# Four image buffers and six row slots in the closing stage of a hybrid attention kernel

## The edit

The row slots become six in place of four, the image buffers four in place of two, with one counter for each image buffer. Both divide the 24 chunks. The token buffers and the PSUM tiles stay two.

```diff
-        SLOTS = 4
+        SLOTS = 6
+        IMGS = 4
...
-        img = sb("oimg", [P, 2, KT, W])
+        img = sb("oimg", [P, IMGS, KT, W])
...
-        stored = [sem(f"o_stored{i}") for i in range(2)]
+        stored = [sem(f"o_stored{i}") for i in range(IMGS)]
...
-            for i in range(2):
-                sp.wait_ge(stored[i], 1 + CHUNKS // 2 * 16)
+            for i in range(IMGS):
+                sp.wait_ge(stored[i], 1 + CHUNKS // IMGS * 16)
...
-                    act.wait_ge(stored[i], 1 + (b * (NC // 2) + c // 2) * 16)
+                    at = n % IMGS
+                    act.wait_ge(stored[at], 1 + n // IMGS * 16)
                     for k in range(KT):
                         act.wait_ge(tok_mm, 1 + KT + n * KT + k + 1)
-                        nc.scalar.activation(img[:, i, k], ps[i][k][:, 0:W], ACT.Identity).then_inc(img_done, 1)
+                        nc.scalar.activation(img[:, at, k], ps[i][k][:, 0:W], ACT.Identity).then_inc(img_done, 1)
                     act.wait_ge(img_done, 1 + KT + (n + 1) * KT)
-                    act.dma_start(out[b:b + 1, :, c * W:(c + 1) * W].rearrange("a (k p) n -> p (a k) n", p=P), img[:, i]
-                                  ).then_inc(stored[i], 16)
+                    act.dma_start(out[b:b + 1, :, c * W:(c + 1) * W].rearrange("a (k p) n -> p (a k) n", p=P), img[:, at]
+                                  ).then_inc(stored[at], 16)
```

## The computation

```python
t = _to_tokens(x)
t = t + _L1_attn_ref(_ln_t(t), K, temperature, bias)
# inside the experts: y_tok = ybuf[idx, pos_g] * (prb * kept)[:, None]
#                     y = nan_to_num(y, nan=0.0, posinf=1e4, neginf=-1e4)
t = t + _L1_ffn_ref(_ln_t(t), gate_w, gate_b, w1, b1, w2, b2)
x = _from_tokens(t, x)          # (B, N, C) -> (B, C, H, W)
```

## Baseline

| what | value |
|---|---|
| time before, median of 3 runs | 2876.44 us (2869.53 to 2882.14) |
| profiled execution, its own time | 2878.45 us |
| its span | 2876.7 us |
| PE, DVE, ACT busy in the span | 93%, 79%, 58% |
| row loads in the stage | 24 x 384 KB, median 4.5 us from issue to landing |
| image stores in the stage | 24 x 384 KB, median 4.3 us from issue to landing |

### One profiled run, no edit

The page is one execution under the profiler, slowest core; times in us unless marked ns, Lnnn a source line. Parts: engine busy times, 40 slices in busy tenths (PEclk is TensorE's granted clock), DMA queues, the critical chain, the costliest instruction groups (busy, mean ns, idle before and its releaser), DMA issues. The chain is left out here.

```text
span 2876.7 us, 48238 instructions
## 1 busy us (share of the span) xinstructions
PE 2679.3 (93%) x17373; PEld 1687.1 (59%) x17373; DVE 2280.2 (79%) x3132; ACT 1674.0 (58%) x1883; POOL 524.7 (18%) x342
## 2 busy tenths in 40 slices
PE   6876999999999999999999998799998699999994
PEld 6775444444444444444444444476665599999993
DVE  6653899998999989999999998466766587778864
ACT  4554888887888878888888886344442122222222
POOL 2332011111011111111111111112234122211210
PEclk9998999999999999999999999898997799999995
DMA  6896231431523314224224110754332322322218
GB/s 240 298 294 229 55 89 43 91 75 23 109 57 76 89 44 98 68 51 87 69 55 89 43 43 25 244 182 124 113 110 66 98 77 77 90 79 74 76 39 265
DMA packets 185439, 298.77 MB, mean 104 GB/s; under 512 B 21080, under 2 KB 156448, under 8 KB 181088
## 3 DMA queue, kind: packets, MB, share of 16 engines
q1 hardware_dynamic: 170591, 264.48, 33.9%
q0 software_dynamic: 8064, 21.54, 2.4%
q10 hardware_dynamic: 6528, 9.44, 0.9%
HBM read 166.95 MB, written 119.02 MB: 99 GB/s over the span
## 5 line engine op out<-in xcount | busy, mean ns | idle before, releaser
L751 ACT ACTIVATE aprobs<-ass 128x1440 f32<-128x1440 f32 (+1 forms) x960 | 1217.3, 1322 | 299.4 <-PE ass L811 296.0
L682 DVE TENSOR_TENSOR asums<-asums,aprobs 128x1920 f32<-128x1920 f32 (+1 forms) x400 | 875.9, 2244 | 57.7 <-ACT aprobs L751 57.6
L2387 ACT ACTIVATE erelu<-eph,eb 128x480 f32<-128x480 f32 x192 | 127.0, 661 | 431.9 <-PE eph L2496 425.2
L626 POOL TENSOR_TENSOR ao<-ao,arden 128x480 f32<-128x480 f32 (+1 forms) x40 | 108.0, 2700 | 1303.6 <-DVE arden L688 1303.6
L825 PE MATMUL aso<-aprobs,v_first 128*32 128x480 f32 (+1 forms) x2880 | 329.4, 560 | 0.0
L825 PE MATMUL aso<-aprobs,av 128*32 128x480 f32 (+1 forms) x2880 | 328.0, 558 | 0.0
L2509 PE MATMUL epy<-ew,ehid 128*120 128x256 f32 x2304 | 275.6, 280 | 0.2 <-DVE ehid L2399 0.2
L2509 PEld LDWEIGHTS epy<-ew,ehid 128*120 128x120 f32 x2304 | 271.2, 182 | 0.4 <-DVE ehid L2399 0.4
L2496 PE MATMUL eph<-ext,ew 128*128 128x480 f32 x1152 | 258.1, 383 | 6.8 <-issue 6.2
L2496 PEld LDWEIGHTS eph<-ext,ew 128*128 128x128 f32 x1152 | 216.6, 190 | 41.4 <-issue 6.6
L811 PE MATMUL ass<-q_first,k_first 128*128 128x480 f32 (+1 forms) x864 | 219.9, 386 | 21.3 <-issue 17.6
(11 more groups left out here) (207 smaller groups left out, 3157.9 us busy)
## 6 DMA issues: line engine op xcount, KB each, us to landing
ewhole<-w SPq DMA_DIRECT2D x16, 1024.0 KB, 6.5
slots<-fzeros SPq DMA_DIRECT2D x30, 396.0 KB, 5.2
ex<-slots SPq DMA_DIRECT2D x24, 495.0 KB, 5.0
cx<-x SPq DMA_DIRECT2D x12, 768.0 KB, 7.3
qh<-chi SPq DMA_DIRECT2D x24, 384.0 KB, 3.3
kh<-chi SPq DMA_DIRECT2D x24, 384.0 KB, 4.0
ql<-clo SPq DMA_DIRECT2D x24, 384.0 KB, 4.3
kl<-clo SPq DMA_DIRECT2D x24, 384.0 KB, 4.6
```

Of the source, the lines that this page charges most:

```text
L626: nc.gpsimd.tensor_tensor(o_sb[:, i, 0:w], o_sb[:, i, 0:w], rden[:, 0:w], ALU.mult).then_inc(scaled, 1)
L682: nc.vector.tensor_tensor(total, first, probs[:, slot:slot + HG, 0:w], ALU.add).then_inc(add_done, 1)
L751: nc.scalar.activation(probs[:, slot:slot + end - t, 0:w], ps_s[:, t % BANKS:t % BANKS + end - t, 0:w], ACT.Exp, scale=SCALE).then_inc(exp ...
L2387: nc.scalar.activation(relu[:, f % 2], ps_h[f % 4][:, 0:RW], ACT.Relu, bias=b1_sb[:, e, f:f + 1]).then_inc(relu_done, 1)
```

## Measured

The edit hardly moved the run time (-0.46%).

| what | before | after |
|---|---|---|
| median, 20 runs each | 2874.2 us (2868.01 to 2886.21) | 2860.06 us (2854.0 to 2871.74) |
| span of the profiled execution | 2876.7 us | 2863.2 us |
| closing stage, first row load to end of span | 69.3 us | 54.8 us |

The ratio is 0.9954, with a 95% interval of 0.9945 to 0.9964: 0.46% faster; the medians differ by 14.1 us, 0.49%. The closing stage of the profiled executions shows the same amount: 2863.2 - 2808.45 = 54.8 us against 69.3, which is 14.5 us less. Each stage length is that of one profiled execution.

What follows compares the result with a forecast made beforehand. The prediction took the shared DMA engines to bound the last stage: 69.3 - 57.1 = 12.2 us of gaps, 2 to 5 kept by the ends, about 7 us of gain expected. 2876.4 - 7 = 2869 us, range 2861 to 2877.

Steps and rivals of the forecast that it cites:

- the prediction's first point: Last stage: ScalarE idles 37.8 us for stores freeing two image buffers; VectorE lost only 5.9 us to row loads.
- the room under the DMA limit: Last stage, 69.3 us: with 57.1 us of fully busy engines, only 12.2 us are gaps.
- fully busy engines: Last stage: DMA share times window length, 46.8 + 6.6 + 3.7 = 57.1 us, taken as engine time that stays.
- the other 12.2 us: Last stage: gaps left from 69.3 - 57.1 us, with the same bytes and time for each packet.
- 2 to 5 us of it for the ends: Last stage: part of the gaps that the first load's latency and the last store's drain keep.
- the same time for each packet: Last stage: assumption, together with the same bytes, under which 57.1 us of DMA engine time stays.
- the thin last stretch after 2860 us: End of last stage, engines 66 and 55% busy: two more stores could be queued, main source of about 7 us gain.
- most of the wait turns into longer transfers: Last stage: most of ScalarE's 37.8 us store wait becomes longer transfers, because more of them share the engines.
- The way to the other side: Last stage: loads six ahead delay each of 24 stores some 0.4 us, about 2886 us; slower by over 0.5%: chance 0.03.

## Looking back

### Why the prediction missed: the direction was right, the gain was twice as large

The forecast was 2869 us, a gain of 7 us, with a range of 2861 to 2877; it gave 0.87 to a change within 0.5%. The kernel took 2860.06 us, 14.1 us less than the 2874.2 us of before (ratio 0.9954, interval 0.9945 to 0.9964), just under the range and still within 0.5%. Landing on that side of 0.5% was luck: the gain was twice the forecast, and the interval reaches 0.55%. Some 2.2 us of the miss lie in the base: the forecast started from 2876.4 us, the median of three runs, and with 20 runs that median is 2874.2.

**Main cause.** The two extra image buffers took away ScalarE's wait for the store of two chunks ago, which had throttled row loads and stores together: TensorE waited 21.9 us in the stage for ScalarE, VectorE 24.3 us for TensorE, and SyncE 42.2 us for VectorE to free a row slot. After the change these are 1.2, 4.0 and 27.6 us. With the image buffers alone the kernel took 2858.9 us against 2871.46 on the same chip, and the closing stage 56.4 us in place of 69.3: 12.9 of the 14.5 us by which the whole change shortens the stage. The wait for stores fell from 37.8 to 4.0 us in that run. With the row slots alone it stayed at 36.3 us, the stage at 68.6 us and the time at 2871.37 us. So the prediction's first point, that the wait for stores sets the pace and that row loads are no large wait, was right. The other 1.6 us of the stage, between one trace and another, are not shown to be the row slots' work.

**The step that failed** is the size of the room under the DMA limit. The prediction multiplied the DMA share by the lengths of the windows, got 57.1 us of "fully busy engines" out of 69.3, took the other 12.2 us as all that could be won, kept 2 to 5 us of it for the ends and expected about 7 us, the low end of what that leaves. That sum took the share for a fill level. The changed kernel reads 1.08 in the windows from 2820 to 2850 us, at 391 to 393 GB/s, where the old one reads 0.99 at 334 GB/s from 2820 to 2830 us: the share is the time that packets are under way, added up, and packets overlap on an engine. In the changed kernel row loads alone, ahead of the first store, read 113.8% at 375 GB/s. In the old kernel the packets of the row loads also lasted longer in the troughs than in the bursts (4.0 against 2.9 us per MB in one of each), and so a trough still looks busy: it reads 1.05 at 388 GB/s from 2840.0 to 2842.3 us and 0.91 at 234 GB/s in the 2.7 us behind. The Trainium skill, Perfetto Trace Analysis, in the section "Identifying the Most-Contended Engine", says to use HBM utilization for DMA instead of occupancy, "since 16 DMA engines make occupancy misleading". The trace agrees that the share misleads: 0.91 at 234 GB/s, 0.99 at 334 GB/s and 1.08 at 391 GB/s.

Taken apart, the stage lost 14.5 us in two terms. Packet time (share times length) fell from 57.1 to 0.97 x 54.8 = 53.2 us, although the prediction held it fixed with "the same time for each packet": 3.9 us, all of it with the row loads, whose packets took 31.9 us before and 27.9 after. What is left of the length beside it fell from 12.2 to 1.6 us: 10.6 us in place of the 7 expected, so the 5 us that were to stay became 1.6. The ends did keep their gaps (1.0 us in the first 4 us, at a share of 0.74, and 3.3 us in the last 6.2 us, at 0.47), but stretches with a share above 1 pay them back.

**A bound from the rate** would have come nearer, as can be said with hindsight. The old trace itself shows bursts at 376 to 423 GB/s between its troughs. Its stage moves 18.97 MB; at 390 GB/s that is 48.6 us. Its own ends leave gaps of 3.9 us (4.0 us at a share of 0.77, 6.7 us at 0.55), which makes 52.5 us, against 54.8 measured.

**Where the gain was expected** was wrong too. The prediction put it mainly into the thin last stretch after 2860 us, where two more stores could be queued. With equal bytes, the first 15.2 MB went from 52.6 to 41.6 us, which is 11.0 of the 14.5 us; the last 3.7 MB gained only 3.5 us, and the last 6.2 us of the stage still run at 175 GB/s. The troughs in the middle, which shares of 0.85 to 0.99 over 10 us hid, were the larger reserve.

**That most of the wait turns into longer transfers** was right in kind: stores land after 6.0 us at the median in place of 4.3, row loads after 9.3 us in place of 4.5. The stage is now largely held by its transfers. With each store cut to half, so that half of the output is left out, it took 49.9 us, 4.9 us less, with all other engine work kept; that is less than the 12.1 us that the missing 4.72 MB take at 391 GB/s, so other work begins to limit there; with eight slots and six image buffers the stage took 55.2 us at the same 389 to 393 GB/s, no better than with six and four.

**The way to the other side**, row loads running ahead and taking the engines from the stores for a time of about 2886 us, did not happen: the six-slot kernel with two image buffers has a ratio of 1.0006 (0.9994 to 1.0018), and its stores land after 4.1 us at the median, not later than the 4.3 us before.

What stays open is why the packets of the row loads became shorter. The runs show with which part of the change it came (the image buffers), and the old trace shows that the long ones lie in the troughs; by what mechanism is not shown.

### What to carry to other kernels

Take the room under a DMA limit from bytes over the best rate that the trace sustains for the same mix of transfers, not from one minus the busy share; a share of 0.85 to 0.99 can hide troughs that show up in slices of a fraction of a us. Where an engine waits for a store to free one of two buffers, look at what stands behind that engine: here it stopped the loads too, so two more output buffers helped both directions. Add depth until the rate is flat; here further slots only lengthened the row loads (11.6 us to land with eight, 9.3 with six).

### What the runs showed of the hardware

The DMA share of a stretch can exceed 1: it reads 1.08 from 2820 to 2850 us in the changed kernel, with loads and stores under way, and 113.8% with row loads alone, from 2810.5 to 2812.4 us (packets, MB, share of 16 engines; q1 carries the row loads, q10 the stores):

```profile
q1 hardware_dynamic: 728, 0.71, 113.8%
```

The two rows of the stage before, then after (packets, MB, share of 16 engines):

```profile
q1 hardware_dynamic: 9744, 9.50, 46.1%
q10 hardware_dynamic: 6528, 9.44, 36.4%
```

```profile
q1 hardware_dynamic: 9737, 9.50, 50.9%
q10 hardware_dynamic: 6528, 9.44, 46.0%
```

Times the stage's length, the stores' packets took 0.364 x 69.3 = 25.2 us before and 0.460 x 54.8 = 25.2 us after. They also took 25.2 us with the image buffers alone and with the slots alone. The row loads' packets took 31.9 us before and 31.4 with the slots alone, but 28.4 with the image buffers alone and 27.9 with both. The same bytes in nearly the same packets were thus 10 to 13% cheaper in packet time with four image buffers than with two, while stores cost the same in either. (With each store cut to half, which leaves out half of the output, the row loads took 29.7 us.)

The dear packets lie in the troughs. In the kernel before, the row loads took 79.1% of 2.4 us for 0.47 MB in the trough from 2842.4 us, which is 4.0 us per MB, and 75.3% of 2.5 us for 0.43 MB in the one from 2853.0 us, 4.4 us per MB. In the bursts from 2840.0 us (28.5% of 2.3 us for 0.23 MB) and from 2850.3 us (31.6% of 2.7 us for 0.29 MB) they took about 2.9 us per MB, as in the kernel after from 2820 to 2850 us (54.4% of 30 us for 5.77 MB, 2.8 us per MB). Why a packet lasts longer in a trough is not shown.
